# Experts' first layer, gate logits and slice logits in fp32 on 64-row halves of the array

## The edit

The three-part products become one fp32 matmul over 64 rows. The weights of expert pairs lie on the two halves of the rows (even experts on rows 0 to 63, odd ones on 64 to 127), and the normed rows are turned in fp32 to both halves. For the slice logits, even token tiles lie on the lower half and odd ones on the upper half. The splits of rows (ScalarE and GpSimd) and of weights (GpSimd, VectorE for the gate) are gone. The turns are made of fp32 matmuls with an identity, half by half, and each half is kept by an activation of its own. The orders of steps of all engines are new. The second layer is as it was.

```diff
-        self.xt12 = [sb(f"xt12_{i}", [P, NT, P], BF16) for i in range(2)]
-        self.xt13 = [sb(f"xt13_{i}", [P, NT, P], BF16) for i in range(2)]
+        self.xt = [sb(f"xt{i}", [P, NT, P]) for i in range(2)]
...
-        for t in range(NT):
-            r = pe.transpose(out[:, t], x[:, t].rearrange("p k c -> p (k c)"), identb)
+        x = self.xn[n % 2]
+        for i in range(4 if k < 2 else 2):
+            for side, rows in enumerate((slice(0, C), slice(C, P))):
+                tile = x[:, 4 * half + i, 0:C] if k < 2 else x[:, 4 * half + 2 * i + side, 1:C + 1]
+                r = pe.matmul(misc.bank[rows, P * i:P * i + P], tile, ident, start=True, stop=True, skip_group_check=True)
...
                 for t in range(NT):
-                    for k, (x, w) in enumerate(((norm.xt12, 0), (norm.xt12, 1), (norm.xt13, 2))):
-                        r = pe.matmul(short[:, E * t:E * t + E], x[b][:, t, :], gwp[:, w, :],
-                                      start=(k == 0), stop=(k == 2))
+                    for rows in (slice(0, C), slice(C, P)):
+                        r = pe.matmul(short[rows, E * t:E * t + E], norm.xt[b][rows, t, rows], gwf[rows, :],
+                                      start=True, stop=True, skip_group_check=True)
...
+                if e == 0:
+                    pe.wait_ge(norm.t_kept, 2 * b + half + 1)
+                if n >= len(ZB):
+                    pe.wait_ge(relu_done, n + 1 - len(ZB))
+                rows = slice(C * (e % 2), C * (e % 2) + C)
+                r = pe.matmul(banks[:, ZB[n % len(ZB)], :], w1f[rows, e // 2, :],
+                              norm.xt[b][rows, 4 * half:4 * half + 4, :].rearrange("p t q -> p (t q)"),
+                              start=True, stop=True)
...
-                for k, (x, w) in enumerate(((norm.xt12, 0), (norm.xt12, 1), (norm.xt13, 2))):
-                    r = pe.matmul(lg[:, t % 2, :], x[b][:, t, :], wsp[w][:], start=(k == 0), stop=(k == 2))
+                rows = sides[t % 2]
+                r = pe.matmul(lg[:, t % 2, :], norm.xt[b][rows, t // 2, :], wxs[rows, :], start=True, stop=True)
...
-m0.first.0-1 a1.sec.3 m0.gates.0 m0.first.2-3 a1.yt m0.gates.1 m0.first.4 a1.proj m0.first.5 m0.second.0-1 m0.gates.2
-m0.first.6 m0.second.2 m0.first.7-8 m0.gates.3 m0.first.9-10 m0.gates.4 m0.second.3-4 m0.first.11-12 m1.turn0
+m0.first.0-1 a1.sec.3 m0.gates.0 m0.first.2-3 m0.second.0 m0.first.4-5 m0.second.1
+m0.gates.1 a1.yt m0.first.6-7 m0.gates.2 a1.proj m0.gates.3 m0.second.2 m0.first.8-9 m0.second.3 m0.first.10
...
-    w1t = w1.transpose(1, 0, 2)
+    w1t = w1.reshape(8, 2, 64, 128).transpose(1, 2, 0, 3).reshape(128, 8, 128)
```

More of the change, by code:

```diff
@@ L924, in step @@
         def step(what, b, arg):
[L925 to L936, removed]
+            if what == "root":
                 norm.pool_ln(pool, item + b, arg)
@@ L1632 @@
 SYNC_ORDER = """
-t0.load t1.load a0.loads a0.stack.1 a0.fetch.1 a0.fill a0.rows.0 m0.loads a0.rows.1-2 a1.stack.0 a1.fetch.0 a0.rows.3
-a1.stack.1 a1.fetch.1 a1.rows.0-3 c0.loads c0.stack.0 c0.fetch.0 a0.end c0.stack.1 c0.fetch.1 c0.rows.0 c1.stack.0
-c1.fetch.0 s0.loads c0.rows.1 c1.stack.1 c1.fetch.1 c1.rows.0-1 s0.add_h.0-1 s1.add_h.0-1 s1.finish c0.end
+t0.load t1.load a0.fill a0.loads a0.stack.1 c0.loads a0.fetch.1 a0.rows.0 m0.loads a0.rows.1-2 a1.stack.0 a1.fetch.0
+a1.stack.1 a0.rows.3 a1.fetch.1 a1.rows.0-3 c0.stack.0 c0.fetch.0 c0.stack.1 c0.fetch.1 a0.end c0.rows.0 c1.stack.0
@@ L1636 @@
+c1.fetch.0 s0.loads c0.rows.1 c1.stack.1 c1.fetch.1 c1.rows.0-1 s0.add_h.0-1 c0.end s1.add_h.0-1 s1.finish
 """
 GPSIMD_ORDER = """
-a0.consts a0.root.0-1 a0.parts.1.0-2 a0.stack.1 m0.weights.0.0 a1.root.0 m0.weights.0.1-4 m0.weights.1.0
-a1.parts.0.0-2 a1.stack.0 a1.root.1 a1.parts.1.0-1 m0.weights.1.1-2 a1.parts.1.2 a1.stack.1 m0.root.0 m0.weights.1.3
-m0.root.1 m0.weights.1.4 m0.x1.0 m0.weights.2.0-1 m0.x1.1 m0.weights.2.2-3 m0.x1.2 m0.weights.2.4 m0.weights.3.0-4
-m1.root.0-1 m0.add.1-2 m1.x1.0-2 m0.add.3-7 m0.yroot.0 m0.add.9-10 c0.root.0 m0.add.11-13 c0.parts.0.0-1 m0.add.14
@@ L1645 @@
+m0.add.14-15 c0.parts.0.2 m0.yroot.1 m1.add.1 c0.root.1 m1.add.2-7 m1.add.9-10 m1.yroot.0 m1.add.11 c1.root.0
+m1.add.12-15 m1.yroot.1 c1.root.1 s0.fold_x s0.root.0-1 s0.weigh.0 s0.loads s0.weigh.1-3 s1.root.0 s0.weigh.4
+s1.root.1 s0.weigh.5-7 s0.bias s1.weigh.0-4 s1.bias s1.weigh.5-7
 """
 SCALAR_ORDER = """
-t0.halves.0-1 t1.halves.0 a0.xt.0-1 a0.qk.0 a0.top.0 a0.qk.1 a0.top.1 t1.halves.1 a0.expand.0-2 a0.expand.4-6
-a0.rows.0 a0.exp.0.0-3 a0.exp.1.0-3 a0.exp.2.0-1 a0.rows.1 a0.exp.2.2-3 a0.exp.3.0-3 a0.exp.4.0-3 a0.exp.5.0 a0.keep.0
@@ L1674 @@
-s1.keep.2 s1.exp.5 s1.keep.3 s1.exp.6-7 s0.spread_out s1.keep.4-5 s1.sums s1.qk s1.v_out s1.keep.6 s1.exps s1.turn_p
-s1.keep.7 s1.spread_out
+t0.halves.0-1 a0.xt.0-1 a0.qk.0 a0.top.0 a0.qk.1 t1.halves.0 a0.top.1 t1.halves.1 a0.expand.0-2 a0.expand.4-6
+a0.rows.0 a0.exp.0.0-3 a0.exp.1.0-3 a0.exp.2.0-1 a0.rows.1 a0.exp.2.2-3 a0.exp.3.0-3 a0.keep.0 a0.exp.4.0-3
+a0.exp.5.0-3 a0.exp.6.0-1 a0.rows.2 a0.exp.6.2-3 a0.exp.7.0 a1.xt.0 a0.exp.7.1-3 a1.qk.0 a1.top.0 a0.keep.1
+a0.exp.8.0-3 a0.exp.9.0-3 a0.exp.10.0-1 a1.xt.1 a0.exp.10.2-3 a0.exp.11.0 a1.qk.1 a1.top.1 a0.exp.11.1-3 a0.exp.12.0-3
@@ L1714 @@
-a1.score.18.0-3 a1.prod.17 a1.score.19.0-2 a1.prod.18 a1.score.19.3 a1.score.20.0 a1.sec.2 a1.score.20.1-3 a1.prod.19
-a1.score.21.0-3 a1.prod.20 a1.score.22.0-2 a1.prod.21 a1.score.22.3 a1.score.23.0 m0.gt a1.score.23.1-3 a1.prod.22-23
-m0.first.0-1 a1.sec.3 m0.gates.0 m0.first.2-3 a1.yt m0.gates.1 m0.first.4 a1.proj m0.first.5 m0.second.0-1 m0.gates.2
-m0.first.6 m0.second.2 m0.first.7-8 m0.gates.3 m0.first.9-10 m0.gates.4 m0.second.3-4 m0.first.11-12 m1.turn0
-m0.gates.5 m0.first.13-14 m0.gates.6 m0.second.5-6 m0.first.15 m1.turn1 m0.first.16-17 m0.gates.7 m1.logits
@@ L1729 @@
-c0.max.0.31 m1.first.24 c0.max.1.0 m1.first.25 c0.max.1.1-2 m1.first.26 m1.second.11 c0.max.1.3 m1.first.27
-m1.gates.11 c0.max.1.4 m1.first.28 m1.gates.12 c0.max.1.5-6 m1.second.12-13 m1.gates.13 m1.first.29 c0.max.1.7-8
-m1.gates.14 m1.first.30 c0.max.1.9 m1.second.14 c0.rows.0 c0.max.1.10-11 m1.first.31 c1.xt.0 c0.max.1.12 m1.gates.15
-c0.max.1.13 m1.second.15 c0.max.1.14 c1.qk.0 c0.max.1.15 c0.score.0.0 c0.max.1.16 c0.score.0.1-2 c0.max.1.17
-m1.joined1 c0.score.0.3 c0.max.1.18-19 c0.score.1.0 c0.max.1.20 c0.score.1.1-3 c0.prod.0 c0.max.1.21 c0.score.2.0-1
@@ L1759 @@
-s0.add_h.1 s1.spread.3 s1.turn.6 s1.eps s1.means s1.qk s1.v_out s1.scores s1.turn_p s1.turn.7 s1.outputs s1.spread_out
-s1.add_h.0-1
+t0.load t0.halves.0-1 t0.join.0-1 t1.halves.0 a0.xt.0-1 a0.qk.0-1 t1.halves.1 a0.expand.0-3 a0.v a0.max.0.0-14
+t1.join.0 a0.max.0.15 t1.join.1 a0.expand.4-7 a0.max.1.0-6 a0.rows.0 a0.max.1.7-15 a0.score.0.0-1 a0.max.2.0
+a0.score.0.2 a0.max.2.1 a0.score.0.3 a0.max.2.2 a0.score.1.0 a0.max.2.3 a0.score.1.1-2 a0.max.2.4 a0.prod.0
+a0.max.2.5-6 a0.score.1.3 a0.score.2.0 a0.max.2.7-8 a0.prod.1 a0.max.2.9-10 a0.score.2.1-2 a0.rows.1 a0.max.2.11
@@ new lines @@
+a0.score.18.2-3 a1.max.1.13-14 a0.score.19.0-1 a1.max.1.15 a0.score.19.2 a1.max.2.0 a0.prod.18 a1.max.2.1
+a0.score.19.3 a1.max.2.2 a0.score.20.0 a1.max.2.3 a0.score.20.1 a1.max.2.4 a0.prod.19 a0.score.20.2 a1.max.2.5-6
+a0.score.20.3 a0.score.21.0-1 a1.max.2.7-8 a0.score.21.2 a1.max.2.9 a0.score.21.3 a1.rows.0 a0.prod.20 a1.max.2.10
+a0.score.22.0-2 a1.max.2.11-12 a0.score.22.3 a1.max.2.13 a0.score.23.0 a0.prod.21-22 a0.score.23.1 a1.max.2.14
+a0.score.23.2 a1.max.2.15 a0.score.23.3 a1.score.0.0-1 a1.max.2.16-17 a0.prod.23 a1.max.2.18 a1.score.0.2
@@ new lines @@
+a1.max.2.19-20 a1.score.0.3 a1.max.2.21 a1.score.1.0 a1.max.2.22-23 a1.score.1.1 a1.max.2.24 a1.score.1.2-3
+a1.max.2.25-27 a1.prod.0-1 a1.rows.1 a1.max.2.28 a1.score.2.0 a1.max.2.29 a1.score.2.1 a1.max.2.30 a1.score.2.2
+a1.max.2.31 a1.score.2.3 a1.score.3.0 a0.sec.3 a1.max.3.0 a1.score.3.1-2 a1.max.3.1 a1.score.3.3 a1.max.3.2
+a1.prod.2-3 a1.score.4.0-1 a1.max.3.3 a0.yt a1.max.3.4 a1.score.4.2 a1.max.3.5 a1.score.4.3 a1.score.5.0 a1.max.3.6
+a0.proj a1.max.3.7 a1.score.5.1-2 a1.max.3.8 a1.score.5.3 a1.max.3.9-10 a1.prod.4 a1.rows.2 a1.score.6.0-2
@@ new lines @@
+a1.score.13.3 a1.score.14.0-1 m0.turn0 a1.score.14.2-3 a1.score.15.0 a1.prod.13 a1.score.15.1-2 a1.prod.14
+a1.score.15.3 a1.score.16.0-1 m0.turn1 a1.score.16.2-3 a1.score.17.0 a1.prod.15 m0.logits a1.score.17.1-3 a1.prod.16
+a1.score.18.0-2 a1.prod.17 a1.score.18.3 a1.score.19.0-2 a1.prod.18 a1.score.19.3 a1.score.20.0-1 a1.sec.2
+a1.score.20.2-3 a1.prod.19 a1.score.21.0-3 a1.prod.20 a1.score.22.0-2 a1.prod.21 a1.score.22.3 a1.score.23.0 m0.gt
+a1.score.23.1-3 a1.prod.22-23 m0.first.0-1 a1.sec.3 m0.gates.0 m0.first.2-3 m0.second.0 m0.first.4-5 m0.second.1
@@ new lines @@
+m0.gates.1 a1.yt m0.first.6-7 m0.gates.2 a1.proj m0.gates.3 m0.second.2 m0.first.8-9 m0.second.3 m0.first.10
+m0.gates.4 m0.second.4 m0.first.11-12 m0.gates.5 m1.turn0 m0.second.5 m0.gates.6 m0.first.13-14 m0.gates.7 m1.turn1
```

(27 more changed lines are left out.)

404 lines of the change are left out of this document (152 added, 252 removed).

## What the kernel has to compute

```python
# mixture of experts: 16 experts, 64 -> 128 -> 64, the best two of each token
gate_logits = x @ gate_w + gate_b                      # 64 -> 16
topk_vals, topk_idx = jax.lax.top_k(gate_logits, K)
h = jax.nn.relu(jnp.einsum('bsh,ehf->bsef', x, w1) + b1)
expert_out = jnp.einsum('bsef,efh->bseh', h, w2) + b2
...
# slice attention: 8 heads, 64 slices
x_mid = (x @ W_x + b_x).reshape(B, N, H, D).transpose(0, 2, 1, 3)
slice_weights = jax.nn.softmax((x_mid @ W_slice + b_slice) / temp, axis=-1)
slice_token = jnp.einsum('bhnc,bhng->bhgc', fx_mid, slice_weights)
```

## Baseline

| what | value |
|---|---|
| time before | 493.13 us, median of 2 runs (490.06 to 496.2) |
| profiled execution, its own time | 489.42 us |
| span of its slowest core | 487.6 us (the cores: 467.9 to 487.6) |
| PE busy | 455.8 us, 93% |
| DVE busy | 349.4 us, 72% |
| ACT busy | 278.1 us, 57% |
| POOL busy | 148.2 us, 30% |
| chain that ended last | PE 71%, DVE 14%, DMA 5%, issue 4%, ACT 3% |

### Profiler output for the unedited kernel

How to read it: one execution, slowest core, us unless ns; L and a number is a source line. 1 busy time by engine, 2 the same in 40 slices (tenths; PEclk the granted TensorE clock), 3 DMA queues, 4 the chain that set the end, 5 groups by cost and what they waited for, 6 DMA issues and landing times.

```text
span 487.6 us, 7990 instructions; the slowest of 8 cores (467.9 to 487.6 us)
## 1 busy us (share of the span) xinstructions
PE 455.8 (93%) x2912; PEld 200.1 (41%) x2912; DVE 349.4 (72%) x768; ACT 278.1 (57%) x547; POOL 148.2 (30%) x147
## 2 busy tenths in 40 slices
PE   7998899999999989999999879999899999968996
PEld 4335335455355433444433424242343423334554
DVE  3157999968778863264947868999799960799831
ACT  1131245666665679877665443566766599736531
POOL 9042004541000292037373330542200015165510
PEclk9888688888888899999999899999999999989999
DMA  7805150235100001000004130005610000000001
GB/s 225 248 0 127 23 179 1 66 66 109 24 2 1 3 3 37 2 0 1 1 1 132 42 91 0 2 1 139 147 68 2 1 2 0 2 0 1 3 22 23
DMA packets 17849, 21.90 MB, mean 45 GB/s; under 512 B 7347, under 2 KB 15195, under 8 KB 17170
## 3 DMA queue, kind: packets, MB, share of 16 engines
q1 hardware_dynamic: 17378, 20.22, 16.1%
q0 software_dynamic: 432, 1.18, 0.9%
HBM read 15.21 MB, written 6.13 MB: 44 GB/s over the span
## 4 chain that ended last, share of the span: by engine, by line
PE 71%; DVE 14%; DMA 5%; issue 4%; ACT 3%; SPq 2%; POOL 1%; DVEq 0%; ACTq 0%; POOLq 0%
PE banks L650 13%; PE banks L621 12%; PE banks L669 12%; PE banks L1039 5%; DVE attn_mxp L761 4%; PE banks L989 4%; PE banks L253 3%; DMA attn_ks<-attn_stack 3%; PE banks L690 2%; PE banks L624 2%; PE banks L672 2%; PE banks L1497 1%; ACT attn_probs L554 1%; DMA attn_stack<-attn_parts 1%; SPq L488 1%
## 5 line engine op out<-in xcount | busy, mean ns | idle before, releaser
L761 DVE TENSOR_REDUCE attn_mxp<-banks 128x1 f32<-128x512 f32 (+3 forms) x320 | 179.8, 603 | 30.4 <-PE banks L621 14.4
L554 ACT ACTIVATE attn_probs<-banks 128x512 f32<-128x512 f32 (+3 forms) x320 | 152.8, 544 | 65.3 <-PE banks L650 22.7
L621 PE MATMUL banks<-attn_ks,attn_qs 99*128 99x512 bf16 (+4 forms) x320 | 112.0, 383 | 8.1 <-DMA attn_ks<-attn_stack 4.2
L669 PE MATMUL banks<-attn_qs,attn_ks 99*128 99x512 bf16 (+4 forms) x320 | 103.7, 368 | 1.8 <-ACT attn_probs L554 1.3
L650 PE MATMUL banks<-attn_probs,attn_v 128*32 128x512 f32 (+3 forms) x640 | 76.9, 571 | 0.2
L968 ACT ACTIVATE moe_hs<-banks,moe_b 128x512 f32<-128x512 f32 x64 | 43.2, 687 | 35.6 <-PE banks L1039 24.0
L72 POOL TENSOR_TENSOR norm_stat<-norm_stat,norm_mhalf 128x4 f32<-128x4 f32 x16 | 16.7, 1047 | 143.2 <-DVE norm_stat L66 143.1
L621 PEld LDWEIGHTS banks<-attn_ks,attn_qs 128*128 128x128 bf16 (+1 forms) x320 | 32.5, 104 | 65.5 <-DVE attn_mxp L761 44.3
L669 PEld LDWEIGHTS banks<-attn_qs,attn_ks 128*128 128x128 bf16 (+1 forms) x320 | 31.1, 101 | 52.4 <-ACT attn_probs L554 36.7
L1039 PE MATMUL banks<-norm_xt,moe_w1p 128*128 128x512 bf16 x192 | 49.7, 383 | 0.0
L922 POOL TENSOR_TENSOR moe_yt<-moe_yt,moe_yw 128x512 f32<-128x512 f32 x28 | 36.1, 1290 | 27.5 <-DVE moe_yw L1138 26.5
(11 more groups left out here) (210 smaller groups left out, 604.5 us busy)
## 6 DMA issues: line engine op xcount, KB each, us to landing
tok_x<-tok_x_dram SPq DMA_DIRECT2D x2, 1152.0 KB, 11.4
attn_stack<-attn_parts SPq DMA_DIRECT2D x11, 192.0 KB, 2.8
tok_x<-tok_x_dram SPq DMA_DIRECT2D x2, 1024.0 KB, 14.2
attn_qs<-attn_stack SPq DMA_DIRECT2D x4, 396.0 KB
attn_ks<-attn_stack SPq DMA_DIRECT2D x4, 396.0 KB
attn_stack<-attn_parts SPq DMA_DIRECT2D x11, 128.0 KB, 2.8
attn_qs<-attn_stack SPq DMA_DIRECT2D x6, 192.0 KB, 4.1
attn_ks<-attn_stack SPq DMA_DIRECT2D x6, 192.0 KB, 4.5
```

The lines of the kernel that those rows point to most:

```text
L554: act_e.activation(probs[:, GH * slot + j, 0:w], scores_t[:, n % SCORES, 0:w], ACT.Exp, scale=SCALE).then_inc(exp_done, 1)
L621: r = pe.matmul(out[:, 0:w], qs[b][0:K, qt // QT, hh // PACK, P * (qt % QT):P * (qt % QT) + P], ks[b][0:K, kh, hh, 0:w], start=True, stop= ...
L669: r = pe.matmul(into, ks[b][0:K, kt // 4, h0 + j, P * (kt % 4):P * (kt % 4) + P], qs[b][0:K, qh, (h0 + j) // PACK, q0 - 512 * qh:512], sta ...
L761: dve.tensor_reduce(mxp[:, k % 4, j, qt % QT, kh:kh + 1], banks[:, plan.bank[n], 0:w], AX.X, ALU.max)\
```

## Forecast, written ahead of the run

TensorE was taken to bound the kernel where the experts begin, VectorE being full later with attn1's maxima. Terms of -9.5 (first layers), -3 (splits) and +2 (logits, turns) gave about -10.5 us: 482.5 us, from 473 to 492.

## Timing with the edit

Run time went down by 4.1%.

The kernel takes 473.47 us, median of 11 runs, against 492.67 us before (10 runs). The ratio is 0.9591, 95% interval 0.9534 to 0.9648: 19 us less, a little under twice the forecast.

The account below looks back on a forecast made before the run.

Parts of the forecast that it names:

- TensorE is relieved of 15.6 us in the first layers.: Experts' first layers: 64 products at 49.7 us become 32 pairs at 1.07 us each, 34.1 us, about 15.6 us less.
- The turns in fp32: Turns of the normed rows on TensorE: made in fp32 they add about 1 us.
- The slice logits were to cost 1 us: Slice phase on TensorE: 16 slice logits as lone fp32 products go from 12.7 to 13.6 us, +1 us.
- Two neighbours on opposite halves run side by side.: First layers: neighbouring fp32 products on opposite row halves overlap like the second layer's column halves, 1.07 us per pair.
- 60% of it reaches the end.: First layers: of the 15.6 us TensorE is relieved of, 60%, 9.5 us, shortens the kernel.
- The reason given: First layers: with two banks a pair waits for both relus of the pair before, some 1.4 us, limiting the gain.
- The splits and the lists.: Slice phase: without splits, normed rows to kept turn falls from 6.4 to about 2.5 us; 3 us gained, part being covered.
- The rival: First layers: no overlap or few pairs, 64 products at 0.85 us take 54.4 us; kernel about 498 us; slower-by-over-2% chance 0.08.

## Looking back

### Why the direction was right and the size wrong

The forecast was 482.5 us, 10.6 us less; measured were 473.5 us, 19.2 us less (ratio 0.959), at the very edge of the range of 473 to 492. The direction held, but one term of the sum was far too large and another far too small. That the sign came out right is in part luck: with the old lists the fp32 product is a loss.

All times "near full clock" below are median spans of the cores whose mean granted clock was 0.96 or more: 467.9 us before, 449.4 us after. Other pairs of times are medians of the slowest core on the same chip, the kernel before last.

**The main cause.** The gain comes from the missing splits together with the new lists of steps, and from neither alone. With the splits gone but the old lists and the old three-matmul product the kernel took 491.9 us against 493.0 (0.998). With the new lists but all splits in place it took 479.7 against 473.7 (1.012). With both, and still the old product, 476.8 against 492.4 (0.968): 15 us, near full clock 467.9 to 452.7. The row splits are the main part of it. Put back as dead weight in the changed kernel, with both turns of an image joined, they gave 491.5 us against 492.4 (0.998, near full clock 467.7); the same lists without them took 475.5 against 493.0 (0.968, 452.0). That is 15.7 us. In 10 us around the second image's turns for the experts TensorE was busy for 5.90 us with the splits and for 8.93 without, in 10 us around its turns for the slice phase for 5.33 and 8.22. What the missing splits allow beside that, to turn and use each half of an image as soon as it is normed, is worth another 2.6 us (452.0 to 449.4). In the traces of before and after TensorE's busy time fell by 3 us and its standing time by 14 (31.8 to 17.7).

**"TensorE is relieved of 15.6 us in the first layers."** Mis-sized: 6.9 us, 49.7 to 42.8. The price of a pair was about right (1.07 taken, 1.13 measured), the count was not: 32 places were assumed where the list has 36, and a place costs 1.19 us. A product that stands alone fills a place as a pair does. The turns in fp32 were to cost 1 us and took 2.1 (4.9 to 7.0). The slice logits were to cost 1 us and cost nothing (12.7 both times): they too are paired in part, 16 in 11 places.

**"Two neighbours on opposite halves run side by side."** Right, and necessary: with all weights on one half two products took 1.98 us instead of 1.13, and the kernel took 492.4 against 489.9, near full clock 470.2 instead of 449.4. But the overlap does not make the gain; it only keeps the fp32 product from costing more than three bf16 matmuls. Against the old product in the same lists it is worth 3.3 us (452.7 to 449.4). The Trainium skill, "TensorE: Matmul & The Clock Gate" (the table in "Why this matters for your kernels", row on small-K matmuls), says that matmuls in distinct row groups run concurrently, and that a single one of 32 rows takes as long as one of 128, so that the gain is the concurrency. The trace agrees on the concurrency: 1.13 us for the pair, 1.12 for one by itself.

**"60% of it reaches the end."** This term, 9.5 us, is the step that failed, with the next one. Both factors are off. The relief was 6.9 us, and in the same lists the fp32 product brought 3.3 us to the end, about half of it. The share is no property of the kernel: with the overlap taken away 21.6 us more of busy time cost 20.8 us, and with all products paired in TensorE's old list the first layers' busy time fell from 54.9 to 40.2 us while the kernel became slower, 475.2 to 479.7 us near full clock. The reason given, that a pair must wait for both relus of the pair before, is not what the traces show: TensorE stood only 0.8 us for relus before the first layers of the changed kernel. In the paired run the relus waited for the products instead, 52.7 us against 29.9, the keeping of the gates stood behind them in ScalarE's list, and TensorE stood 8.4 us for that. The Trainium skill, "TensorEngine Tiling (Array Packing)" (PSUM Bottleneck), warns that packing speeds up TensorE but not the taking out of its banks. This run agrees in part: TensorE did wait for a bank to be taken out, but because of the order in ScalarE's list, while ScalarE itself stood waiting.

**The splits and the lists.** The forecast gave the missing splits 3 us, in the slice phase only, and set GpSimd's weight splits off the path; the new lists got no term at all. Measured, the two together are worth 15 us. The path in the slice phase did shorten as forecast (6.4 us to 2.2 for the first half), and from the first to the last slice logit it took 3.0 us less by the medians of the cores (45.4 to 42.4), but 1.7 of that came back behind the last logit. Most of the gain lies elsewhere: 5.5 us before the first expert and 6.9 between the experts and the slice logits, where no expert's product had changed. What was missed is that steps in an in-order list cost what stands behind them, not their own time. With the splits back, ScalarE waited 3.15 us for the normed rows before its copy, and TensorE 3.89 us for the step behind that copy, while TensorE's own wait for the split was 0.78 us.

**The clock, which the forecast left out.** TensorE's standing seems to be paid twice. With the row splits back two slice logits took 1.38 us before that wait of 3.89 us and 2.08 behind it. The kernel before shows the same pattern: the first line below is its core 6, in the slice phase, the second core 5 of the changed kernel there.

```profile
410.00:420.00 10.00, 6.82 (x35) 3.52 (x37) 7.07 (x14) 4.78 (x8) 6.37 (x8) 0.66 0.00 0
390.00:400.00 10.00, 8.78 (x53) 4.67 (x51) 9.78 (x26) 5.20 (x10) 4.35 (x6) 1.00 0.00 0
```

Cut into windows of 10 us, from 210 us on each core of the kernel before has three to six windows with a clock below 0.97, and the changed kernel has one on one of its eight cores, its last. How much of the 15 us comes by the clock and how much by the standing itself is not separated.

**The rival.** "No overlap, or seldom two together: 498 us." As a mechanism it was real. With no overlap the kernel took 492.4 us against 489.9 (1.005), and with the old lists, which pair only 36 of 64 products, 504.95 against 489.89 (1.031; near full clock 475.2 us against 467.9, 1.016). It was priced with 0.85 us for a lone product, which no row shows; measured were 1.006 in a row of them and 1.12 alone.

**What stays open.** The cost of the row splits divides as 2.0 us to the first expert, 3.1 in the experts, 2.1 between them and the slice logits and 6.1 behind (medians of the stretches of the two kernels with joined turns, with and without the row splits; they need not add up to 15.7). Why it falls so is not shown. The weight splits were never put back alone. The kernel with all splits reached its first expert 4.3 us later than that with the row splits only (187.9 against 183.6 us), but these two differ in the product and the form of the turns too. In the run with the row splits the places of the copies were chosen by hand, so its 0.998 is the price of the splits in those places, and better ones may cost less.

### What to carry to other kernels

In kernels of in-order lists a step's cost is what it makes the list behind it wait for. Price the steps that a change removes by that, stage by stage, and give the reordering that they make possible a term of its own. Count packed matmuls in places: here a half-array product alone costs as much as two (1.12 and 1.13 us), and pairs pay only where the other engines' lists are placed for them. Before crediting a change with its headline operation, run it with the old operation and the new schedule.

### What the runs showed of the hardware

Two fp32 products of 64 rows by 128 columns over 512 columns take 1.13 us on different row halves and 1.98 us on the same; one alone takes 1.12, and 1.006 in a row of them on the same half. A bf16 matmul that reads every second 16-bit word took 387 to 388 ns in the median on every core, against 379 for packed words, so reading fp32 words as bf16 in place cost about 2%.

The granted clock is a large part of the metric. In the same execution of the changed kernel cores at 0.987 to 0.996 took 447.1 to 450.4 us and cores at 0.932 to 0.934 took 467.4 to 470.3 us, with the same work. The whole difference lies ahead of the experts: the low cores reached the first expert at 200.0 to 201.4 us, the others at 179.5 to 181.9, and from there on the stretches agree (106.3 to 107.5, 88.7 to 90.0, 72.3 to 72.4 us). It is not a matter of standing still: on core 7 (first line), busy for 60.00 of 60 us, the clock was 0.81, on core 5 (second line) 1.00.

```profile
60.00:120.00 60.00, 60.00 (x438) 30.81 (x439) 50.07 (x125) 36.76 (x84) 12.46 (x14) 0.81 0.35 82
60.00:120.00 60.00, 59.74 (x497) 30.96 (x497) 55.13 (x137) 41.19 (x96) 12.46 (x14) 1.00 0.27 60
```

On one chip all cores of the kernel before had 0.967 or more and it took 473.7 us; on another some had 0.92 and it took 489.9. On a third it took 492.4 in the median, and 474.6 in the one execution of 13 in which all cores had 0.970 or more.

A second loss of clock comes late, around the turns. With the row splits back TensorE was busy for 5.33 of 10 us from 410 us on and the clock row was 0.78, and 0.88 in the next window, in which it was busy throughout. It does not follow every such stretch: at 200 us the same core was busy for 5.90 of 10 us with a clock of 1.00. Without the splits both windows have 1.00.
